# Order of the first loads and products, and of the last two pairs' outputs, in a three-stage cross-attention block

**Trace summary.** One profiled execution on the slowest core, in us unless ns is written; L12 is line 12 of the kernel. 1 busy time (PEld: TensorE's weight loads), 2 busy tenths in 40 slices (PEclk: granted clock), 3 DMA queues, 4 the chain that ended last, 5 costly groups with the idle time before them and its releaser, 6 DMA issues.

```text
span 225.8 us, 5512 instructions; the slowest of 8 cores (223.4 to 225.8 us)
## 1 busy us (share of the span) xinstructions
PE 212.9 (94%) x1398; PEld 189.1 (84%) x1398; DVE 169.9 (75%) x379; ACT 144.6 (64%) x303; POOL 144.5 (64%) x222
## 2 busy tenths in 40 slices
PE   6599999999799999999999899999999999999995
PEld 4399868799588999999898688998898999978785
DVE  1344667989999979687937779999999978795432
ACT  3445685677668767677836656588778765764430
POOL 1036589979968976665960894468998866083410
PEclk9758999999999999999999999999999999999889
DMA  5976896476594353626300046926443022000000
GB/s 124 278 278 140 223 327 181 115 226 204 150 205 142 130 170 97 204 59 237 93 12 0 0 108 194 271 109 144 137 163 96 3 95 74 22 1 0 3 0 23
DMA packets 9247, 28.44 MB, mean 126 GB/s; under 512 B 1153, under 2 KB 1921, under 8 KB 9218
## 3 DMA queue, kind: packets, MB, share of 16 engines
q1 hardware_dynamic: 9218, 28.10, 42.7%
HBM read 27.96 MB, written 0.13 MB: 124 GB/s over the span
## 4 chain that ended last, share of the span: by engine, by line
PE 81%; DVE 7%; issue 4%; DMA 3%; ACT 2%; SPq 1%; DVEq 0%; ACTq 0%
PE scores_ps L922 17%; PE cmix_ps L1054 17%; PE g_ps L922 9%; PE x_ps L1065 7%; PE pT_ps L1027 6%; PE q_bank L922 6%; PE pT_ps L922 4%; PE cmix_ps L922 4%; DMA raw_vo<-weights 3%; PE q_bank L1131 2%; PE x_ps L922 2%; DVE cT_raw L710 1%; PE q_bank L948 1%; PE pT_ps L1249 1%; PE pT_ps L1035 1%
## 5 line engine op out<-in xcount | busy, mean ns | idle before, releaser
L335 POOL TENSOR_TENSOR w_kq_parts<-raw_kq,w_kq_parts 128x256 fp32r<-128x256 f32 x72 | 51.4, 746 | 28.0 <-ACT w_kq_parts L443 27.2
L335 POOL TENSOR_TENSOR w_vo_parts<-raw_vo,w_vo_parts 128x256 fp32r<-128x256 f32 x72 | 54.0, 784 | 17.4 <-ACT w_vo_parts L443 16.7
L1054 PE MATMUL cmix_ps<-probsT,c_parts 128*128 128x256 f32 x384 | 49.8, 284 | 0.1
L1054 PEld LDWEIGHTS cmix_ps<-probsT,c_parts 128*128 128x128 f32 x384 | 47.5, 191 | 0.4 <-issue 0.3
L471 ACT ACTIVATE cT_raw<-scores_ps,softmax_stats 128x512 f32<-128x512 f32 x33 | 22.7, 689 | 11.6 <-DVE softmax_stats L697 9.4
L486 ACT ACTIVATE probsT<-pT_ps 128x512 fp32r<-128x512 f32 (+1 forms) x34 | 18.4, 584 | 12.2 <-PE pT_ps L1027 11.9
L688 DVE TENSOR_REDUCE softmax_stats<-scores_ps 128x1 f32<-128x512 f32 x33 | 22.5, 681 | 2.9 <-PE scores_ps L922 2.4
L719 DVE TENSOR_TENSOR probsT<-pT_ps,probsT 128x512 fp32r<-128x512 f32 (+1 forms) x34 | 21.3, 665 | 1.0 <-ACT probsT L486 0.2
L1027 PE MATMUL pT_ps<-ident,cT_raw 128*128 128x128 f32 x132 | 19.4, 276 | 2.2 <-DVE x L747 0.8
L1027 PEld LDWEIGHTS pT_ps<-ident,cT_raw 128*128 128x128 f32 x132 | 14.7, 141 | 5.9 <-issue 5.0
L443 ACT ACTIVATE w_kq_parts<-raw_kq 128x1024 fp32r<-128x1024 f32 x18 | 19.1, 1064 | 0.6 <-PE q_bank L922 0.6
(11 more groups left out here) (155 smaller groups left out, 431.5 us busy)
## 6 DMA issues: line engine op xcount, KB each, us to landing
raw_vo<-weights SPq DMA_DIRECT2D x19, 512.0 KB, 4.8
raw_kq<-weights SPq DMA_DIRECT2D x18, 512.0 KB, 6.0
pair_rows_sb<-pair_rows SPq DMA_DIRECT2D x16, 384.0 KB, 5.5
raw_kq<-weights SPq DMA_DIRECT2D x2, 256.0 KB, 4.1
cT_raw<-cT SPq DMA_DIRECT2D x1, 512.0 KB, 8.1
c_raw<-c_rows SPq DMA_DIRECT2D x1, 512.0 KB, 6.9
stage_bias<-stage_bias_rows SPq DMA_DIRECT2D x3, 128.0 KB, 7.6
xT_raw<-xT SPq DMA_DIRECT2D x1, 128.0 KB, 2.6
```

The lines of the kernel that those rows point to most:

```text
L335: ins = nc.gpsimd.tensor_tensor(wS[half][:, s, LO, at], raw[half][:, n % RAW_SLOTS, at], wS[half][:, s, HI, at].bitcast(F32), ALU.subtract)
L1054: ins = nc.tensor.matmul(cmix_ps[:, j], cS[:, s, c, j * P:(j + 1) * P], probsT[:, part, c], start=(c == 0 and (part, s) == (HI, LO)), stop ...
```

**Timings so far.**

- median of 3 runs: 227.41 us (227.29 to 229.01)
- the profiled execution, its own time: 227.32 us
- span of the slowest core (core 4): 225.8 us
- spans of the eight cores: 223.4 to 225.8 us
- mean granted TensorE clock, cores 0 to 7: 0.985, 0.992, 1.000, 0.992, 0.970, 0.985, 0.977, 0.985
- busy share: TensorE, VectorE, ScalarE, GpSimd: 94%, 75%, 64%, 64%
- PEclk, 40 slices of 5.6 us: 9758999999999999999999999999999999999889
- DMA read: 27.96 MB

**Computes.**

```python
# stage 0: one head of width 256, no biases
x = x + alpha * ((softmax((x @ wq.T) @ (c @ wk.T).T / 16) @ (c @ wv.T)) @ wo.T)
# stages 1 and 2: 16 heads of 128, each with one extra key/value (bias_k, bias_v)
for l in (1, 2):
    h = layer_norm(x)
    kh, vh = concat(c @ wk + bk, bias_k), concat(c @ wv + bv, bias_v)
    x = x + softmax((h @ wq + bq) @ kh.T / sqrt(128)) @ vh @ wo + bo
# stage 3
h = layer_norm(x)
out = x + gelu(h @ w_fc1 + b_fc1) @ w_fc2 + b_fc2
```

**Modification.** The context (cT) is loaded ahead of the first value and output weights, and c_raw ahead of block 4. ScalarE and VectorE split the context in two halves before the value weights, and these too are split in two parts. TensorE does the scores before output_weights, and the transposes of the probabilities before context_outputs. START_FILL goes from 8 to 11, QUERY_FILL from 2 to 4, and two later fills from 4 to 2. The first key and query weights come from a DRAM array of their own. For the last pair (LAST = 16) the context mix, the mix and one PSUM bank have buffers of their own; head_outputs(15) moves behind mix_context(16), attention_out(15) behind head_outputs(16), and both pairs' outputs accumulate in one bank with a single add_out.

```diff
-START_FILL, QUERY_FILL, KEY_FILL = 8, 2, (2, 0, 4, 4, 0, 5, 0, 7)
+LAST = LAYERS * PAIRS
+START_FILL, QUERY_FILL, KEY_FILL = 11, 4, (2, 0, 2, 2, 0, 5, 0, 7)
...
-            sp.dma_start(raw_first(WQ), w_dram[0, 0, :, PART:]).then_inc(d_wq, 16)
-            sp.dma_start(raw_first(WK), w_dram[0, 0, :, :PART]).then_inc(d_raw[0][0], 16)
+            sp.dma_start(raw_first(WQ), first_dram[WQ]).then_inc(d_wq, 16)
+            sp.dma_start(raw_first(WK), first_dram[WK]).then_inc(d_raw[0][0], 16)
+            sp.dma_start(cT_raw[:], cT_dram).then_inc(d_cT, 16)
             load_half(0, 1)
-            sp.dma_start(cT_raw[:], cT_dram).then_inc(d_cT, 16)
             load_half(1, 0)
+            load_half(2, 0)
+            load_half(3, 0)
+            sp.dma_start(x[:], x_dram).then_inc(d_x, 16)
             sp.dma_start(vecs[:], vec_dram).then_inc(d_vecs, 16)
-            load_half(2, 0)
-            sp.dma_start(x[:], x_dram).then_inc(d_x, 16)
-            load_half(3, 0)
             load_rows(1)
+            sp.dma_start(c_raw[:], c_dram).then_inc(d_c, 16)
             load_half(4, 0)
-            sp.dma_start(c_raw[:], c_dram).then_inc(d_c, 16)
...
             w0_hi(WK)
-            act.wait_ge(d_raw[1][0], 16)
-            nc.scalar.activation(wS[1][:, 0, HI], raw[1][:, 0], ACT.Copy).then_inc(vo0_hi, 1)
             queries_hi(0)
             act.wait_ge(d_cT, 16)
-            nc.scalar.activation(cT[:, HI].rearrange("p c t -> p (c t)"), cT_raw[:], ACT.Copy).then_inc(cT_hi, 1)
+            for c in range(DC):
+                nc.scalar.activation(cT[:, HI, c], cT_raw[:, c * T:(c + 1) * T], ACT.Copy).then_inc(cT_hi, 1)
             g_parts_hi(0)
+            act.wait_ge(d_raw[1][0], 16)
+            for which in (WV, WO):
+                nc.scalar.activation(first_part(HI, which), raw_first(which), ACT.Copy).then_inc(vo0_hi, 1)
             split_hi(1, 0)
+            exps(0, 0)
             act.wait_ge(vo_done, 1)
             nc.scalar.activation(voS[:, HI], vo_ps, ACT.Copy).then_inc(vo_hi, 1)
             split_hi(2, 0)
-            exps(0, 0)
+            probsT_hi(0)
             for j in range(2):
                 context_outputs_hi(j)
-            probsT_hi(0)
...
                     if a == PAIRS - 1:
                         next_keys(l, 1)
+                    if n == LAST + 1:
+                        attention_out(LAST - 1)
...
-                    if 1 <= a:
+                    if 1 <= a and n != LAST:
                         head_outputs(n - 1)
...
-                    if 1 <= a:
+                    if n == LAST:
+                        head_outputs(n - 1)
+                    elif 1 <= a:
                         if a + 2 < PAIRS and has_keys(n + 2):
                             scores(n + 2, (0,))
                         attention_out(n - 1)
...
             keep_clock(QUERY_FILL, ones_columns, S1)
             q_times_k(0)
+            scores(0, (0,))
             output_weights()
-            scores(0, (0,))
+            transposes(0)
             for j in range(2):
                 context_outputs(j)
-            transposes(0)
```

More of the change, by code:

```diff
@@ L124, in build_program @@
     w_dram = dram("weights", [BLOCKS, 2, P, HALF])
+    first_dram = dram("first_weights", [2, P, PART])
     vec_dram = dram("vecs", [P, VECS])
@@ L175, in build_program, with pair_columns @@
         voS, cvoS = cmS[:].rearrange("p s c h q -> p s c (h q)"), kS[:, max(KEY_PAIRS) - 1].rearrange("p s h (c d) -> p s (h c) d", d=D)
+        def pair_columns(parts):
+            return parts.rearrange("p s (a h q) -> p s a h q", a=2, h=2)
+        last_cmS, last_mixS = pair_columns(kS[:, 1, :, 0]), kS[:, 1, :, 1, 0:PW].rearrange("p s (h q) -> p s h q", h=2)
         geluS = kS[:, 0].rearrange("p s h (f q) -> p s (h f) q", q=QN)
@@ L189, in build_program, with cm_parts, mix_parts, v_add_of @@
         spread, mix_sum, v_add, mix_full = (c_raw[:, i * 2 * QN:(i + 1) * 2 * QN].rearrange("p (a q) -> p a q", a=2) for i in range(4))
+        last_v_add = cT_raw[:, 0:PW].rearrange("p (h q) -> p h q", h=2)
+        last_x_ps = scores_ps[:, 0].rearrange("p (h s q) -> p h s q", h=2, s=2)
+        def cm_parts(n):
+            return last_cmS if n == LAST else cmS
+        def mix_parts(n):
+            return last_mixS if n == LAST else mixS
+        def v_add_of(n):
+            return last_v_add if n == LAST else v_add
+        def x_of(n):
+            return last_x_ps if n == LAST else x_ps
         h_full = q_rows[:].rearrange("p (c q) -> p c q", c=DC)
@@ L200, in build_program @@
         warm = sb("warm", [P, 1])
-        d_xT, d_wq, d_x, d_cT, d_c, d_vecs, d_rows, d_up_bias, d_out = (sem(f"d_{s}") for s in ("xT", "wq", "x", "cT", "c", "vecs", "rows", "up_bias", "out"))
+        d_xT, d_wq, d_x, d_c, d_vecs, d_rows, d_up_bias, d_out = (sem(f"d_{s}") for s in ("xT", "wq", "x", "c", "vecs", "rows", "up_bias", "out"))
+        d_cT = sem("d_cT")
         d_raw = [[sem(f"d_raw_{s}{i}") for i in range(RAW_SLOTS)] for s in ("kq", "vo")]
@@ L258, in load_half @@
                     if n == RAW_SLOTS:
-                        sp.wait_ge(in_lo, IN_WK + 1) if half == 0 else sp.wait_ge(vo0_lo, 1)
+                        sp.wait_ge(in_lo, IN_WK + 1) if half == 0 else sp.wait_ge(vo0_lo, 2)
                     else:
@@ L490, in value_biases @@
                 l, i = layer_of(n)
-                if n > 1:
+                if 1 < n < LAST:
                     act.wait_ge(mix_ready, n - 1)
@@ L494, in value_biases @@
                 for h in range(2):
-                    ins = nc.scalar.activation(v_add[:, h], bcast_ps[:, h], ACT.Identity, bias=vec(l, BV, 2 * i + h),
+                    ins = nc.scalar.activation(v_add_of(n)[:, h], bcast_ps[:, h], ACT.Identity, bias=vec(l, BV, 2 * i + h),
                                                scale=vd[:, l, 2 * i + h:2 * i + h + 1])
@@ L499, in cmix_hi @@
             def cmix_hi(n):
-                if n > 1:
+                if 1 < n < LAST:
                     act.wait_ge(x_done, n - 1)
                 act.wait_ge(c_done, n)
-                nc.scalar.activation(cmS[:, HI], cmix_ps[:], ACT.Copy).then_inc(c_hi, 1)
+                nc.scalar.activation(cm_parts(n)[:, HI], cmix_ps[:], ACT.Copy).then_inc(c_hi, 1)
             def mix_hi(n):
-                act.wait_ge(o_done, n)
+                if n < LAST:
+                    act.wait_ge(o_done, n)
                 act.wait_ge(first_term_ready, n)
-                nc.scalar.activation(mixS[:, HI], mix_sum, ACT.Copy).then_inc(x_hi, 1)
+                nc.scalar.activation(mix_parts(n)[:, HI], mix_sum, ACT.Copy).then_inc(x_hi, 1)
             def normalized_hi(k):
@@ L571, in _ @@
                     n = n0 + a
-                    if 1 <= a:
+                    if 1 <= a and n - 1 < LAST:
                         value_biases(n - 1)
@@ L593, in _ @@
                         keys_hi(l + 1, 2)
+                    if n == LAST:
+                        cmix_hi(n)
+                        value_biases(n)
                     if 1 <= a:
@@ L604, in _ @@
                             keys_hi(l + 1, k)
-                    if a < PAIRS:
+                    if a < PAIRS and n < LAST:
                         cmix_hi(n)
@@ L723, in cmix_lo @@
                 dve.wait_ge(c_hi, n)
-                nc.vector.tensor_tensor(cmS[:, LO], cmix_ps[:], cmS[:, HI].bitcast(F32), ALU.subtract).then_inc(c_lo, 1)
+                nc.vector.tensor_tensor(cm_parts(n)[:, LO], cmix_ps[:], cm_parts(n)[:, HI].bitcast(F32), ALU.subtract).then_inc(c_lo, 1)
             def mix_first(n):
@@ L729, in mix_first @@
                 dve.wait_ge(x_done, n)
-                nc.vector.tensor_tensor(mix_sum, x_ps[:, :, 0], v_add, ALU.add).then_inc(first_term_ready, 1)
+                nc.vector.tensor_tensor(mix_sum, x_of(n)[:, :, 0], v_add_of(n), ALU.add).then_inc(first_term_ready, 1)
             def mix_second(n):
@@ L736, in mix_second @@
                 dve.wait_ge(first_term_ready, n)
-                nc.vector.tensor_tensor(mix_full, x_ps[:, :, 1], mix_sum, ALU.add).then_inc(mix_ready, 1)
+                nc.vector.tensor_tensor(mix_full, x_of(n)[:, :, 1], mix_sum, ALU.add).then_inc(mix_ready, 1)
             def mix_lo(n):
@@ L741, in mix_lo @@
                 dve.wait_ge(x_hi, n)
-                nc.vector.tensor_tensor(mixS[:, LO], mix_full, mixS[:, HI].bitcast(F32), ALU.subtract).then_inc(x_lo, 1)
+                nc.vector.tensor_tensor(mix_parts(n)[:, LO], mix_full, mix_parts(n)[:, HI].bitcast(F32), ALU.subtract).then_inc(x_lo, 1)
             def add_out(n):
-                dve.wait_ge(x_added, n)
+                dve.wait_ge(x_added, min(n, LAST - 1))
                 dve.wait_ge(o_done, n + 1)
@@ L753, in keys_meanwhile @@
                             keys_lo(k, i)
-                dve.wait_ge(x_added, k * PAIRS + 1)
+                dve.wait_ge(x_added, min(k * PAIRS + 1, LAST))
                 link(nc.vector.bn_stats(bn[:], x[:]))
@@ L788, in _ @@
             queries_lo(0)
```

(47 more changed lines are left out.)

**After the run.** Change in run time: -0.72%.

The changed kernel takes 226.78 us (median of 20 runs, 224.72 to 239.0), the kernel before, timed beside it, 227.62 us. The ratio is 0.9928, with a 95% interval of 0.9904 to 0.9953: 0.7% faster, 1.6 us, where 3.8 us were forecast. Its profiled execution took 227.65 us. Some runs of every kernel have one half of the chip at a lower clock (near 0.87 in most, with 236 us and more) or lie over 1.5% above the kernel's fastest; the medians hold all runs, while the ratios and the averages of spans leave these out.

The account below looks back on a forecast made before the run. The prediction took a start chain held by transfers and ScalarE's order, then TensorE over 95% busy until the tail. Start and tail gains gave 227.4 - 3.0 - 0.8 = 223.6 us; range 222.0 to 225.4.

Parts of the forecast that it names:

- The start on a core that keeps its clock: Start, TensorE: scores 11.0 to 12.4 us, first keys at 18.9; cores that keep their clock gain about 2.3 us.
- The start on the slowest core: Start: first layer's keys at 18.9 us instead of 22.14, 3.2 us earlier; 3.0 us counted in the sum.
- strongest way to no gain: Start: TensorE's new waits drop the clock, scores and outputs run at half rate, 227.9 us; within 1% 0.12, slower 0.03.
- The clock's worth: Start, clock 0.5 around 12 us: at full clock scores take 1.4 us, not 2.55, the product half of 2.79.
- cores whose clock never fell: Start before the change: these cores start their keys at 21.0 to 21.7 us and gain about 2.3.
- The tail: End: last context mix starts 1.1 us earlier, with head_outputs(15) behind it filling the wait for the mix's split; 0.8 counted.
- a late split of the probabilities: End: the probabilities' second half is split late, so 0.8 us is counted where the mix starts 1.1 earlier.
- The passing on of the gain: From first keys to tail: TensorE over 95% busy, weight splits and transfers move forward too, so the start's gain passes on.

**Why the prediction was wrong.**

**The measured outcome and its cause.** The kernel became 0.7% faster (ratio 0.9928), 1.6 us, and not 3.8. What it gained is in the first 20 us, where the first layer's keys, the product that all later work follows, start 1.45 us earlier on the mean of the profile's cores (19.75 against 21.2 us). The largest piece of that is one move: ScalarE copies the first queries without first waiting for the value weights. Made alone on the kernel before, the move took 1.0 us off the mean of the eight spans, brought the keys forward by 1.2 us and gave a ratio of 0.996 (0.9924 to 0.9995); that is more than half of the 1.8 us by which the mean span fell in all. What the change would be worth without this move was not measured. The other 2.2 us of the forecast are missing because the tail gave nothing where 0.8 us were forecast (the 0.48 us of its new order were undone by a pause that the new start moved onto its path), and because the start gave less than 3.0 us, and on the slowest core of the profile nothing.

**The start on a core that keeps its clock: nearly right.** The prediction had the first keys at 18.9 us and 2.3 us gained where the clock had been up. On the six cores without an early clock fall the keys came at 19.0 to 19.4, against 20.8 to 21.9 on the eight cores before: 2.0 us on average. The steps ran at the rates forecast: the query-key product in 1.45 us instead of 2.79, the output weights in 1.67 instead of 2.87.

**The start on the slowest core: the step that failed most.** The prediction counted 3.0 us for the start. It took the core with the latest keys (22.14 us) and put it on the timetable of a core whose context lands near 9.3 us and whose clock stays up, 3.2 us earlier. In the profile after, one core's context landed at 10.25 us, TensorE waited 2.36 us for it, the clock was half from 12 to 16 us, and its keys came at 22.3. The prediction had this as its strongest way to no gain (TensorE's new waits drop the clock, and the scores run at half rate); it came true on one core, and a second, with 1.85 us of wait, had its keys 1.4 us late. With eight cores the slowest sets the time, and it is made anew each run: the middle, which the change does not touch, varies by up to 3 us from core to core. Six more clock-keeping matmuls in the wait kept every clock up before 20 us in the profile and still gave no better time (ratio 0.9936); there another core was the slowest, with 174.6 us in the middle. The gain to forecast was the mean core's, not the worst core's repair.

**The clock's worth.** The prediction priced the half-rate steps by the granted clock. The record does not show all of them. Before the change core 2 had a clock of 1.00 all along, and its product took as long as where the record said 0.50 (TensorE's timeline, then the window of that core, with the clock third from the end):

```profile
10.71 2.79 PE L922 MATMUL g_ps<-qS,w_kq_parts 128*128 128x128 f32 x12 [1.42 <-ACT qS L452]
```

```profile
10.00:14.00 4.00, 3.29 (x15) 3.32 (x16) 2.69 (x3) 2.02 (x5) 0.00 (x0) 1.00 1.01 335
```

All eight cores ran the output weights in 2.75 to 2.87 us, whatever their record. So "cores whose clock never fell" named no faster group: the durations were half-rate on all. The range given for them, keys at 21.0 to 21.7 us, also has as its ends two cores (7 and 0) whose record is 0.50 from 10 to 16 us. The Trainium skill, in TensorE: Matmul & The Clock Gate, section "Seeing it yourself", warns that the clock events in a trace have been seen to be unreliable; this trace agrees, with 2.79 us at a recorded 1.00.

**The tail: the mechanism right, the sum wrong.** The forecast was 0.8 us from the mix of the last pair moving ahead of eight head-output matmuls: 1.1 us earlier, less a late split of the probabilities. With the old start the new tail does save, but 0.48 us (27.07 against 27.55 us from the mix of pair 15 to the last matmul where the clock was kept): the last mix began 0.9 us earlier against the mix of pair 15 and then lasted 3.45 us instead of 3.04, waiting inside for that split. So the split cost 0.4 us and was put at 0.3, and the earlier start was 0.2 us short. With the new start the stretch is 27.7: nothing is left. The new start gives VectorE four more instructions, waits counted, and VectorE pauses 0.35 us ahead of its 700th and its 828th instruction, in each of the four kernels with that start and no further instructions on VectorE. The 828th is the low part of the mix of pair 14, with the rescaling of the probabilities, the add of pair 14 and the last transposes behind it. With five more instructions at VectorE's start it was another instruction that met the pause, and the stretch fell to 27.05, though the whole kernel took as long as without them, as pauses then stood elsewhere. The old tail loses the same with the new start (28.15 against 27.55). A wait that is removed on TensorE also ran into this: the last mix came only 0.3 us earlier after that of pair 15 (6.77 against 7.06 us), since the add of pair 14 had to release the transposes.

**The tail's clock.** In the profile six cores instead of two lost 1.25 us to a fall near the end. Shortened fills looked like the reason; with them restored the share of cores with one fall in all runs was 45%, with the change 41%. So the fills are not shown to matter, one execution's count varies (two to six of eight cores in the kernels with the new start and the new tail), and no part of the result is laid on it.

**The passing on of the gain: right.** The forecast passed the start's gain on in full, and the stretch from the first keys to the mix of pair 15 averages 172.5 us in both kernels.

**The range.** The forecast range, 222.0 to 225.4 us, missed 226.78. The range left no room for a tail that gives nothing and a slowest core that gains only what the mean gains: 227.6 - 1.8 = 225.8 by the means alone.

**What to carry to other kernels.**

Put each copy that a ready product waits for ahead of an in-order engine's wait on a later load; that one move gave more than half of this change's gain. With eight cores, forecast the mean core and leave the distance to the slowest one as it is, unless the cause of that distance is common to all cores. Judge TensorE's rate by the durations of equal matmuls, not by the clock record alone, and before crediting a change in one stage look whether the stages that it leaves alone kept their length to a tenth of a us.

**What the runs showed of the hardware that was not expected.**

- VectorE's stream has places, 128 instructions apart here (the 700th and the 828th), where an instruction starts 0.40 us after the wait ahead of it has ended instead of 0.05, on every core and in every profile with that stream. With five instructions added ahead, other instructions stand at these places: the new 700th starts 0.40 us after its wait, where the same instruction had started after 0.07 as the 695th. The Trainium skill, in Runtime: NRT & Kernel Launch, section "Instruction fetch mechanics", says that instructions are fetched in blocks and that the fetch is hidden behind the issue; whether the pause is that fetch no run here shows, but 0.35 us each time were not hidden, and the kernel's end took 0.62 us longer.
- TensorE ran 12 matmuls of 128 columns in 2.79 us with a recorded clock of 1.00 on one core, and in 1.45 us with the same record in the changed kernel.
- The eight cores of one program differ by up to 3 us in a stretch of 172 us with the clock kept (171.5 and 174.6 us with the six extra matmuls in the wait), and the core that does so changes from run to run.
